# Layer 0 attention front reordered with grouped value products, and constant matmuls placed in PE's waits

**Profile.** The page is one execution under the profiler, slowest core; times in us unless marked ns, Lnnn a source line. Parts: engine busy times, 40 slices in busy tenths (PEclk is TensorE's granted clock), DMA queues, the critical chain, the costliest instruction groups (busy, mean ns, idle before and its releaser), DMA issues.

```text
span 1168.6 us, 19008 instructions
## 1 busy us (share of the span) xinstructions
PE 1066.1 (91%) x6484; PEld 867.2 (74%) x6484; DVE 759.6 (65%) x1312; ACT 542.8 (46%) x1069; POOL 341.4 (29%) x233
## 2 busy tenths in 40 slices
PE   5986978999998999899999999999999999798865
PEld 4543477999997666588888888888888888676732
DVE  1534455555563666688788888788888887563636
ACT  1412244544442322355666666556666666433413
POOL 6326014434432300031123333321233333403402
PEclk9995989999999999999999999999999999989988
DMA  8302126566551332501222212122221111223010
GB/s 264 94 1 87 76 96 208 201 241 220 198 188 47 111 108 81 209 4 26 40 41 39 34 33 31 21 38 39 39 39 35 32 35 27 39 74 149 1 58 19
DMA packets 70365, 97.06 MB, mean 83 GB/s; under 512 B 35345, under 2 KB 52913, under 8 KB 69170
## 3 DMA queue, kind: packets, MB, share of 16 engines
q1 hardware_dynamic: 70322, 96.50, 29.0%
HBM read 91.58 MB, written 4.90 MB: 83 GB/s over the span
## 4 chain that ended last, share of the span: by engine, by line
PE 71%; DVE 17%; issue 5%; ACT 3%; POOL 2%; DMA 2%; DVEq 0%; SPq 0%; ACTq 0%; POOLq 0%
PE PS L1429 11%; PE PS L1321 11%; PE PS L1449 10%; PE PS L1439 7%; PE PS L1340 5%; DVE qsL L998 3%; DVE pL L1024 3%; DVE scores L1004 3%; PE PS L1378 2%; PE PS L1397 2%; PE PS L1387 2%; PE PS L1506 2%; PE PS L1212 2%; PE PS L1466 1%; PE PS L1194 1%
## 5 line engine op out<-in xcount | busy, mean ns | idle before, releaser
L1004 DVE TENSOR_SCALAR_CACHE_REDUCE scores<-PS 128x512 f32<-128x512 f32 x256 | 173.9, 689 | 89.5 <-PE PS L1429 88.2
L724 ACT ACTIVATE scores<-scores,nmX 128x512 f32<-128x512 f32 x256 | 181.9, 714 | 52.7 <-DVE nmX L1008 52.2
L742 ACT ACTIVATE pH<-PS 128x1024 fp32r<-128x1024 f32 x128 | 130.9, 1023 | 153.2 <-PE PS L1439 153.2
L542 POOL TENSOR_TENSOR wrow<-wrow,winv 88x1024 f32<-88x1024 f32 x16 | 30.3, 1891 | 466.7 <-DVE winv L1044 466.7
L1024 DVE TENSOR_TENSOR pL<-PS,pH 128x1024 fp32r<-128x1024 f32 x128 | 156.1, 1220 | 7.3 <-ACT pH L742 7.3
L1439 PE MATMUL PS<-ident,scores 128*128 128x128 f32 x1024 | 136.7, 274 | 17.7 <-ACT scores L724 15.8
L1439 PEld LDWEIGHTS PS<-ident,scores 128*128 128x128 f32 x1024 | 116.1, 141 | 44.2 <-issue 33.7
L1449 PE MATMUL PS<-pH,kvH 128*128 128x256 f32 x512 | 147.2, 287 | 0.4
L1449 PE MATMUL PS<-pH,kvL 128*128 128x256 f32 x512 | 145.4, 284 | 0.0
L1449 PE MATMUL PS<-pL,kvH 128*128 128x256 f32 x512 | 145.1, 283 | 0.0
L1429 PE MATMUL PS<-kvTH,qsH 128*128 128x512 f32 x256 | 112.1, 438 | 1.5 <-DVE qsL L998 1.5
(11 more groups left out here) (298 smaller groups left out, 2304.2 us busy)
## 6 DMA issues: line engine op xcount, KB each, us to landing
rawG<-in_wg SPq DMA_DIRECT2D x16, 768.0 KB, 4.4
rawU<-in_wu SPq DMA_DIRECT2D x16, 768.0 KB, 5.8
rawD<-in_wd SPq DMA_DIRECT2D x16, 768.0 KB, 7.2
wrow<-in_w SPq DMA_DIRECT2D x16, 352.0 KB
win<-in_win SPq DMA_DIRECT2D x1, 4640.0 KB, 18.4
wblk<-blocks SPq DMA_DIRECT2D x4, 1056.0 KB, 8.0
wb<-w_rows SPq DMA_DIRECT2D x32, 128.0 KB, 3.3
wqX<-in_wqX SPq DMA_DIRECT2D x16, 256.0 KB, 2.6
```

What stands on the lines that cost most here:

```text
L724: act.activation(at, at, ACT.Exp, bias=nmX[:, b, q:q + 1], accum_out=csum[:, b, q, c:c + 1]).then_inc(exp_done, 1)
L742: act.activation(pH[:, c % 2], PS[:, 2 + 2 * (c % 2):4 + 2 * (c % 2), :].rearrange("p k (h t) -> p (k h) t", t=T), ACT.Copy).then_inc(pH_r ...
L1004: dve.tensor_scalar(sp_[:, q, c * CH:(c + 1) * CH], PS[:, q, :], 1.0, None, ALU.mult, ALU.max, accum_out=cmax[:, q, c:c + 1]).then_inc(sX_ ...
```

**Starting point.**

| | before |
|---|---|
| time, median of 3 | 1171.95 us (1168.52 to 1172.91) |
| profiled execution | 1170.29 us |
| its span | 1168.6 us |
| mean granted clock | 0.96 |
| PE busy | 1066.1 us (91%) |
| VectorE (DVE) busy | 759.6 us (65%) |
| ScalarE (ACT) busy | 542.8 us (46%) |
| GpSimd (POOL) busy | 341.4 us (29%) |
| chain that ended last | PE 71%, DVE 17%, issue 5%, ACT 3%, POOL 2%, DMA 2% |

**Task.**

```python
x = x + L0_xattn(layernorm(x), ctx)   # Q = x Wq.T; K, V = ctx Wkv.T; causal softmax; Wout
x = x + L0_attn(layernorm(x))         # qkv + bias; RMS norm and rotation of q, k; window mask; Wo + bo
x = x + L0_ffn(layernorm(x))          # router, 32 experts, top 8
x = x + L1_xattn(layernorm(x), ctx)   # 16 heads against 4096 rows of context
x = x + L1_attn(layernorm(x))         # state-space block
x = x + L1_ffn(layernorm(x))          # quantized gate/up/down

# the core of L0_xattn (causal) and of L0_attn (window of 64, 4 kv heads)
scores = einsum('bhqd,bhkd->bhqk', qh, kh) * scale
attn   = softmax(where(mask, scores, fill), axis=-1)
out    = einsum('bhqk,bhkd->bhqd', attn, vh).reshape(b, sq, H) @ Wout.T
# in L0_attn, before the rotation:
rms = sqrt(mean(x * x, axis=-1, keepdims=True) + 1e-8);  x = x / rms * w
```

**Modification.**

1. Loads: the context and the K half of its weights come ahead of x, the V half behind x.
2. The V product stands behind the turning of x. ScalarE turns x first, then copies K; VectorE copies V. q is released in two halves.
3. In both attentions the value products of four heads stand together, first the four of 256 columns, then the four of 128, each to its own 32 PSUM partitions. PT has eight buffers in place of four. Inverses and the last projections stand in another order.
4. The power of -0.5 on GpSimd is replaced by a square root on ScalarE and a reciprocal on VectorE, and the second product of the rotation stands behind the mean square. Two square root / exponential instructions on one element stand around this part.
5. GpSimd does all four context chunks ahead of its work for the second layer norm.
6. `stay_awake(count, bank)` writes `count` matmuls of a constant (bf16, 128x128 by 128x512) into a PSUM bank that holds nothing needed. Its calls stand at 15 places, with the counts in the diff.

```diff
+        busyB = sb("busyB", [P, 512], BF16)
-        gap = A("gap", [P, 21 * 256])
+        gap = A("gap", [P, 14 * 256])
-        pr = A("pr", [P, 4, CAUSAL]); PT = A("PT", [P, 4, CAUSAL])
+        pr = A("pr", [P, 4, CAUSAL]); PT = A("PT", [P, 8, CAUSAL])
...
@@ block.sync
+            sp.dma_start(ctxT[:], a["ctxT"]).then_inc(ctxT_in, 16)
+            sp.dma_start(wkvA[:, 0:D], a["wkvA"][:, 0:D]).then_inc(wkvA_in, 16)
             sp.dma_start(x[:], a["x"].rearrange("o (t p) d -> p (o t) d", p=P)).then_inc(x_in, 16)
-            sp.dma_start(ctxT[:], a["ctxT"]).then_inc(ctxT_in, 16)
-            sp.dma_start(wkvA[:], a["wkvA"]).then_inc(wkvA_in, 16)
+            sp.dma_start(wkvA[:, D:2 * D], a["wkvA"][:, D:2 * D]).then_inc(wvA_in, 16)
...
@@ block.gpsimd
+            pool.memset(busyB[:], 1.0).then_inc(consts_ready, 1)
...
-                if c == 1:
-                    rstd(1)
-                    pool.wait_ge(boB_in, 16)
-                    for t in range(NT):
-                        pool.wait_ge(xn_ready, NT + t + 1)
-                        pool.tensor_tensor(x[:, t, :], x[:, t, :], boB[:], ALU.add).then_inc(bo_added, 1)
-                    for t in range(NT):
-                        pool.wait_ge(msq, t + 1)
-                        pool.tensor_tensor(rms[:, t, :], ms[:, t, :], mhalfB[:], ALU.pow).then_inc(rms_ready, 1)
+            rstd(1)
+            pool.wait_ge(boB_in, 16)
+            for t in range(NT):
+                pool.wait_ge(xn_ready, NT + t + 1)
+                pool.tensor_tensor(x[:, t, :], x[:, t, :], boB[:], ALU.add).then_inc(bo_added, 1)
             rstd(2)
...
@@ block.scalar
-            act.wait_ge(kvA_ps, 1)
-            act.activation(kTA[:], PS[:, 0:2, :].rearrange("p b (h t) -> p (b h) t", t=T), ACT.Copy).then_inc(kvA_ready, 1)
-            act.activation(vA[:], PS[:, 2:4, :], ACT.Copy).then_inc(kvA_ready, 1)
...
             for t in range(NT):
                 turned_tile(0, t, 4)
-            act.wait_ge(q_ps, 1)
-            act.activation(qTA[:], PS[:, 6:8, :].rearrange("p b (h t) -> p (b h) t", t=T), ACT.Copy, scale=HD ** -0.5).then_inc(q_ready, 1)
+            act.wait_ge(kvA_ps, 1)
+            act.activation(kTA[:], PS[:, 0:2, :].rearrange("p b (h t) -> p (b h) t", t=T), ACT.Copy).then_inc(kvA_ready, 1)
+            for m in range(2):
+                act.wait_ge(q_ps, m + 1)
+                act.activation(qTA[:, 2 * m:2 * m + 2], PS[:, 6 + m, :].rearrange("p (h t) -> p h t", t=T), ACT.Copy, scale=HD ** -0.5).then_inc(q_ready, 1)
             attention(0)
...
+            def roots(t):
+                act.wait_ge(msq, t + 1)
+                act.activation(rms[:, t, :], ms[:, t, :], ACT.Sqrt).then_inc(rms_ready, 1)
+
+            act.wait_ge(consts_ready, 9)
+            act.activation(warm[:], warm[:], ACT.Sqrt).then_inc(warm_done, 1)
+            qkv_out(0)
+            squares(0)
+            qkv_out(1)
+            roots(0)
+            squares(1)
+            roots(1)
+            act.wait_ge(warm_done, 1)
+            act.activation(warm[:], warm[:], ACT.Exp).then_inc(warm_done, 1)
...
@@ block.vector
             layer_norm(0)
+            dve.wait_ge(kvA_ps, 2)
+            dve.tensor_copy(vA[:], PS[:, 2:4, :]).then_inc(kvA_ready, 1)
             attention(0)
...
                 dve.tensor_tensor(ab[:, 0], src, tabs[:, t, 0], ALU.mult).then_inc(dve_step, 1)
-                dve.tensor_tensor(ab[:, 1], src, tabs[:, t, 1], ALU.mult).then_inc(dve_step, 1)
-                step.n += 2
+                step.n += 1
                 dve.wait_ge(sq_ready, t + 1)
                 step(dve.tensor_reduce(ms[:, t, :], sq[:], AX.X, ALU.add))
-                step(dve.tensor_scalar(ms[:, t], ms[:, t], 1.0 / HD, RMS_EPS, ALU.mult, ALU.add))
-                dve.sem_inc(msq, 1)
+                dve.tensor_scalar(ms[:, t], ms[:, t], 1.0 / HD, RMS_EPS, ALU.mult, ALU.add).then_inc(msq, 1)
+                step(dve.tensor_tensor(ab[:, 1], src, tabs[:, t, 1], ALU.mult))
...
                 dve.wait_ge(rms_ready, t + 1)
+                step(dve.reciprocal(rms[:, t, :], rms[:, t, :]))
...
@@ block.tensor
+            def stay_awake(count, bank):
+
+                for _ in range(count):
+                    pe.matmul(PS[:, bank, :], identE[:], busyB[:], start=True, stop=True, skip_group_check=True)
...
-                def values(h):
-                    t, j = h // 4, h % 4
-                    pe.wait_ge(pT_ready, 16 * k + h + 1)
-                    if j == 0 and t >= 2:
+                def values(t):
+                    pe.wait_ge(pT_ready, 16 * k + 4 * t + 4)
+                    if t >= 2:
                         pe.wait_ge(oT_ready, 4 * k + t - 1)
-                    rows = slice(HD * j, HD * j + HD)
-                    pe.matmul(PS[rows, 6 + t % 2, 0:T], v(t, j, 0), PT[:, h % 4, 0:T], start=True, stop=False, skip_group_check=True)
-                    mm = pe.matmul(PS[rows, 6 + t % 2, P:T], v(t, j, 1), PT[:, h % 4, T:CAUSAL], start=False, stop=True, skip_group_check=True)
-                    if j == 3:
-                        mm.then_inc(o_ps, 1)
+                    for j in range(4):
+                        pe.matmul(PS[HD * j:HD * j + HD, 6 + t % 2, 0:T], v(t, j, 0), PT[:, (4 * t + j) % 8, 0:T], start=True, stop=False, skip_group_check=True)
+                    for j in range(4):
+                        mm = pe.matmul(PS[HD * j:HD * j + HD, 6 + t % 2, P:T], v(t, j, 1), PT[:, (4 * t + j) % 8, T:CAUSAL], start=False, stop=True, skip_group_check=True)
+                    mm.then_inc(o_ps, 1)
...
                 scores(0)
                 scores(1)
+                stay_awake(6, 5)
                 for h in range(NH):
                     turn(h)
+                    if h in (0, 2):
+                        stay_awake(2, 6)
+                    if k == 0 and h == 3:
+                        pe.wait_ge(q_ready, 2)
                     if h % 2 and h // 2 + 2 < 8:
                         scores(h // 2 + 2)
-                    if h:
-                        values(h - 1)
                     if h % 4 == 1 and h > 4:
+                        values(h // 4 - 1)
                         inverse_turned(h // 4 - 1)
...
-                inverse_turned(3)
-                values(NH - 1)
                 pe.wait_ge(wo_in, 16)
                 project(0)
+                inverse_turned(3)
+                values(3)
+                project(1)
                 inverse_spread(3)
-                for kt in range(1, KT):
-                    project(kt)
+                project(2)
+                project(3)
...
+            stay_awake(16, 5)        # ahead of the bias and qkv product
...
             for t in range(NT):
+                stay_awake(6 + 8 * t, 3)
                 pe.wait_ge(qk_ready, t + 1)
...
+            stay_awake(3, 4)         # behind the turning of q and k
...
+            stay_awake(14, 0)        # ahead of turn_tile(2, t, 4)
...
+            stay_awake(10, 7)        # ahead of the first gate_up
...
+            stay_awake(24, 0)        # ahead of turn_tile(4, t, 4)
...
+            pe.wait_ge(zs_ready, NT)
+            stay_awake(8, 7)         # ahead of the product of C and B
             pe.wait_ge(ssm_act.sem, ssm_act.at("silu", CT))
-            pe.wait_ge(zs_ready, NT)
...
             log_decay(0, 0, 0)
+            stay_awake(8, 7)
...
+            stay_awake(10, 7)        # ahead of the turning of y
...
+            stay_awake(40, 4)        # ahead of the turning of xq
...
+            stay_awake(4, 6)         # behind it
...
+            stay_awake(8, 1)
             turn_inner(0)
             down_inner(0)
             pe.wait_ge(us_ready, 4 * NT)
+            stay_awake(8, 2)
             turn_inner(1)
             down_inner(1)
```

More of the change, by code:

```diff
@@ L135, in perceiver @@
         tabs = A("tabs", [P, NT, 2, NQK, HD])
-        qkv = A("qkv", [P, NT, QKV]); sq = A("sq", [P, NQK, HD]); ms = A("ms", [P, NT, NQK]); rms = A("rms", [P, NT, NQK]); mhalfB = A("mhalfB", [P, NQK])
+        qkv = A("qkv", [P, NT, QKV]); sq = A("sq", [P, NQK, HD]); ms = A("ms", [P, NT, NQK]); rms = A("rms", [P, NT, NQK]); warm = A("warm", [1, 1])
         ab = A("ab", [P, 2, NQK, HD]); qk = A("qk", [P, NT, NQK, HD])
@@ L208, in perceiver @@
         quant.close()
-        x_in = sem("x_in"); ctxT_in = sem("ctxT_in"); wkvA_in = sem("wkvA_in"); wqA_in = sem("wqA_in")
+        x_in = sem("x_in"); ctxT_in = sem("ctxT_in"); wkvA_in = sem("wkvA_in"); wvA_in = sem("wvA_in"); wqA_in = sem("wqA_in")
         woA_in = sem("woA_in"); wqkvB_in = sem("wqkvB_in"); woB_in = sem("woB_in"); smallB_in = sem("smallB_in"); bqkv_in = sem("bqkv_in"); boB_in = sem("boB_in")
@@ L222, in perceiver @@
         tabs_ready = sem("tabs_ready"); bo_added = sem("bo_added")
-        qkv_ps = sem("qkv_ps"); qkv_ready = sem("qkv_ready"); sq_ready = sem("sq_ready"); msq = sem("msq"); rms_ready = sem("rms_ready")
```

(33 more changed lines are left out.)

**Estimate beforehand.** PE was taken to bound both short attentions, with more to gain where it idles; 4 + 6 + 8 + 5 + 5 + 8 - 6 = 30 us, taken as 31: 1141 us, 8 times in 10 between 1124 and 1156.

**Outcome.** The edit saved 2.7% of the run time.

| | before | after |
|---|---|---|
| time, median of 4 | 1172.43 us | 1140.86 us (1139.68 to 1141.27) |
| ratio to before | | 0.9729, 95% interval 0.9696 to 0.9763 |
| span of the profiled execution | 1168.6 us | 1139.5 us |
| mean granted clock | 0.96 | 0.984 |

The account below looks back on a forecast made before the run.

Parts of the forecast that it names:

- The front: Start of layer 0: with V on VectorE, K behind x and reordered loads, q product 3 to 5 us sooner: 4 us gained.
- Replacing two powers of 3.91 and 3.55 us: Rotation in layer 0: square roots on ScalarE replace GpSimd's two chained powers, leaving under 1 us: 6 us gained.
- Grouped values: Both short attentions: overlapping column groups cut 12 us of values per attention to 6 or 7: 8 us gained for both.
- Keeping the clock up in the second attention: First 15 us of the second attention, 14.21 us of PE work at 0.50: full clock gains about 5 us.
- The clock in other places: About 5 us after the idle stretch ahead of 1020 us; 8 near 75, 107, 130, 153 us and in the router's stage.
- overruns: Counted matmuls that outlast their waits at four places, each an estimated 0.22 us at full clock: about 6 us lost.
- The way to a slower kernel: No column-group overlap, a bubble per group, 193 low-clock matmuls: 40 us added against 25 gained, 1187 us; slower: 0.03.

**Why the kernel became 31.6 us faster.**

**The cause.** The value products of four heads, put together, overlap in PE's four column groups (each writes its own 32 of the 128 PSUM partitions): 0.78 us for four heads where one head took 0.77. PE bounded both attentions, so each became about 8.5 us shorter at the full clock: with the products head by head again and all else of the change kept, the kernel took 1159.62 us in place of 1140.86, and the attentions 41.5 us in place of 33.0. Fewer changes between products of different shape don't explain it: one head's 256-column product alone takes 0.45 us up to the start of its 128-column one, with weights of the same 128x32, and four of them one after the other would need 1.8 us. In the second attention this pays only at the full clock. Before, PE was granted 0.50 of it (1.2 of 2.4 GHz) in that attention's first 14 us. With all counted matmuls (those of a constant, issued by `stay_awake`) taken out of the changed kernel the clock was 0.50 for some 36 us of it, the grouped attention lasted 46.24 us, no less than the 45.84 of before, and the kernel took 1154.4 us. Without both parts it took 1160.97 us, and the second attention 44.93 us, 12 of them at 0.50; that leaves about 10 us of the gain (ratio 0.9911) to the new front, the rotation and the other changes of order. The Trainium skill, in "TensorEngine Tiling (Array Packing)", under "Key Properties", says that tiles of the array work independently and can run matmuls in parallel. The 1536 columns in 0.78 us agree.

**The forecast was 1141 us and came true as a sum; several of its terms did not. In the traces the gain is 29.1 us.**

- *The front was to gain 4 us, by a q product that starts 3 to 5 us sooner.* In the trace of the changed kernel it gained 7.55. Part of this is chance: in six further traces with the same front the first mask product started 0.4 to 2.7 us later. These are its rows in the kernel before, in the changed kernel, and in one that differs from it only inside the groups of value products:

```profile
26.26 0.48 PE L1191 MATMUL PS<-maskA,identE 128*128 128x384 bf16 x2 [1.21 <-ACT qTA L629]
18.71 0.49 PE L1214 MATMUL PS<-maskA,identE 128*128 128x384 bf16 x2
21.13 0.49 PE L1214 MATMUL PS<-maskA,identE 128*128 128x384 bf16 x2
```

  Over the seven traces the q product started 3.4 to 6.1 us sooner than in the one trace of before (11.80 to 14.47 against 17.91 us), in the middle 4.8, as forecast. What the sum left out is the release of q in halves: from the start of the q product to the first mask product it is 6.91 us in place of 8.35, 1.4 us less.

- *Replacing two powers of 3.91 and 3.55 us was to gain 6 us.* This step failed: they gained 3.6. Most of the first power's 3.91 us turned into a wait. The mean square that the first root takes is ready at 73.6 us, but ScalarE takes the root behind its copy of the second qkv tile, whose product ends at 75.03 us, and so at 75.76. With the powers put back, and the qkv product at the same clock, the first tile was multiplied only 0.7 us later than with the roots, counted from the turning of x, the second 3.3 us later, and the second attention started 3.6 us later. What the sum missed was ScalarE's own queue: an instruction of 0.22 us was priced, not what stands ahead of it. That is also a load of the activation table ahead of the square root, 1.28 us long:

```profile
69.56 1.28 ACT L647 ACT_TABLE_LOAD   x1
```

  With it the copy of the first qkv tile starts 2.7 us after the second turning of x, in place of 1.1 with the powers; it cost nothing here, since the root waited anyway. The whole kernel took 1150.24 us with the powers, 9.4 us more, of which its trace shows 5.2; its executions spread from 1146 to 1153 us.

- *Grouped values were to gain 8 us for both attentions, at 6 to 7 us in place of 12 for the values of one.* The mechanism, column groups that overlap, was right; the term was half of what it measured, 8.5 us in each attention. The overlap was fourfold, so the values of an attention fell from about 12.3 us (16 times 0.77) to 3.1 (4 times 0.78). About 9 us of PE time went, and nearly all of it came back as time, as PE had bounded every step. (Without counted matmuls the first attention became 8.1 us shorter by the grouping, 32.64 against 40.69 us; with them, against the kernel before, 7.7.) Head by head the chain of waits from 20 to 62 us holds PE alone; grouped, VectorE's maxima and copies take part of it, so the two engines now share the bound, with 0.8 us of idle PE from 26 to 44 us. These are the shares by line, of the changed kernel with head-by-head values and then of the changed kernel itself (26 to 44 us):

```profile
by line: PE PS L1235 20.9%; PE PS L1217 16.4%; PE PS L1226 16.4%; PE PS L1255 14.7%; PE PS L1236 8.3%; PE PS L1214 6.4%; PE PS L1250 5.9%; PE PS L1202 5.4%; PE PS L1301 4.1%; PE PS L1244 2.7%
```

```profile
by line: PE PS L1217 19.5%; PE PS L1226 15.3%; DVE nmx L867 13.1%; PE PS L1249 11.6%; DVE PT L872 10.3%; PE PS L1214 7.2%; DVE recT L881 6.0%; issue 4.5%; DVE oT L886 3.2%; PE PS L1234 3.2%; PE PS L1254 2.4%; PE PS L1243 1.8%; PE PS L1236 1
```

  The values were L1235 and L1236 with 29.2% of the chain; grouped they are L1234 and L1236 with about 4 or 5%.

- *Keeping the clock up in the second attention was to gain 5 us.* With head-by-head values it gains 3.4 (41.49 against 44.93 us), or 4.4 against the kernel before. With grouped values it is 13.2 us (32.99 against 46.24). The two terms were added as if independent. They are not: without counted matmuls the low clock lasted three times as long in the grouped attention as in the ungrouped one (36 against 12 us, with all else the same; 14 in the kernel before), and the grouping cost 1.3 us there in place of gaining 8.5. Why the clock rises later with the grouping isn't shown. The Trainium skill, in "TensorE: Matmul & The Clock Gate", under "What's actually happening", writes that "the default state is throttled, and activity releases the throttle". The fall ahead of this attention agrees: before, PE was busy 6.67 of the 17 us from 80 to 97 and was at 0.50 from there on. But 20 us at 0.50 with PE busy 10.00 of 10 us shows that a busy PE alone did not release it here.

- *The clock in other places was to gain 13 us, 5 of them behind the idle stretch near 1020 us, and overruns to cost 6.* The overruns were right in kind and place, and somewhat low: 2.8 us ahead of the qkv product, 1.5 near 990 us, and 1.73 us twice, 7.8 in all. With 40 of these matmuls taken out (the 16, both eights, and eight of 24 near 990 us) the kernel took 1134.46 us, 6.4 less, and the 16 ahead of the bias did not keep the clock even when they stood. The last stage, from the turning of x for the state-space block, gave 4.6 us with 3.5 us of overruns in it, 8.1 without them. The places near 75 and 153 us gave next to nothing, and the router's stage nothing. There the router's weights were turned 1.75 us sooner, but the store that they wait for stands in SyncE's queue behind the loads of the third pair of experts, and these wait for GpSimd's split of a pair before. It started 2.0 us behind the turning in place of 0.8, and landed after 6.89 us in place of 6.17, so the 1.75 us were gone. Another 2.5 us went between the router and the state-space block; 1.3 of them are one product at the start of the long attention (2.79 against 1.48 us) that fell into a low stretch in the changed kernel and not in the one before. That loss is chance: in the kernel that differs only inside the groups of value products the product took 1.48 us and the whole stretch 2.8 us less.

- So, in the trace, 3.5 us too little for the front and 9 too little for the values stood against about 2.4 too much for the rotation, 1.5 too much for the clock in the second attention, 5 too much for the clock elsewhere, 2 too little for the overruns, and two losses that the sum did not have: 1.3 by a longer low stretch in the qkv product (8.46 us where two other traces with the same work have 7.12) and 2.5 in the long middle. Some 2 us of the front and the last two vary by chance from one execution to the next. That the total came so near is a balance of errors, and luck.

- *The way to a slower kernel, no overlap and 193 matmuls at the low clock, adding up to 1187 us,* did not happen: the overlap was fourfold, and PE ran most of the counted matmuls in 0.22 us each (3.45 us for 16, 5.18 for 24), as estimated. Its 40 us were too low for its own condition: 193 matmuls are 42 us at the full clock, and at the low one, where ten took 3.99 us ahead of the first expert product, they would be about twice that.

**What stays open.** The 13.5 us of the counted matmuls weren't split among their 15 places, apart from the four where they were surplus; by stages they gave 13.2 us in the second attention and 4.4 in the last stage, and took back 4.2 in the others. Why the clock stayed low so much longer in the grouped attention, and why the powers cost 9.4 us by the medians and 5.2 in the trace, is not settled. What the front gains can't be told to better than 4.9 to 7.6 us, as there is one trace of the kernel before.

**What to carry to other kernels.**

Products that write 32 of the 128 PSUM partitions each are worth collecting until all four column groups have one, wherever PE bounds the stage: four cost what one did. Price a faster PE stage together with the clock that it will be granted, since the same grouping was worth 8.5 us in an attention at full clock and cost 1.3 us in one that began at half; and count filler matmuls against the measured wait (0.22 us each), because every one past it is paid in full. Before a slow instruction is replaced by a fast one on another engine, read what stands ahead of the new one in that engine's queue. And before a stage's gain is read from two traces, look whether its time and its clock repeat in other traces with the same instructions: here they differed by up to 2.7 us.

**What the runs showed of the hardware.**

- PE starts products of different column groups out of the program's order, as the trace lists them: in the order 256, 128, 256, 128 columns, head by head, the four products of 256 columns were under way within 0.06 us (four records start from 31.99 to 32.03 us), and the first of 128 started 0.46 us after the first of them. The group took 0.81 us, against 0.78 with the 256s first in the program. The Trainium skill, in "TensorE: Matmul & The Clock Gate", under "The mechanism", says that matmuls start and end in program order without reordering. For products in different column groups this trace shows otherwise, and the measurement decides.
- The granted clock can fall although PE has been busy without a gap. It was 1.00 from 44 to 58 us with PE busy 8.00 of 8 and 6.00 of 6 us, and 0.50 from 60 to 66 us, with PE busy 5.99 of 6; the mean of 0.83 from 58 to 60 puts the fall near 59.3 us, where the turning of x ends. What ran ahead of the fall was the projection, 16 constant products of 512 columns, 2.8 us of a bias product with a single row, and a turn. Without the 16 constant products the clock fell as well. The low stretch lasted 6.8 us here and 3.4 us in other kernels with the same instructions at this place.
- It can also stay low although PE is busy: 0.50 from 90 to 110 us with 10.00 of 10 us busy in both halves, where the work was turns, scores and grouped values. With the values head by head and nothing else changed it rose after 12 us of this attention.
- Changing ScalarE from its other functions to the square root, and back to the exponential, put a table load of 1.28 us in its queue each time (at 69.56 and at 79.09 us).
